# A two-dimensional LSTM on diagonals: recurrent products in fp32 on diagonals of 49 to 92 cells instead of 73 to 92

## The chip, the core and the metric

The kernel runs on one core of a Trainium2 chip. Its time is the device time of one execution in microseconds (us), the median of several executions. A profiled execution comes with it, from which all rows below are read. PE is the matrix engine TensorE (PEld is its weight load), DVE is VectorE, ACT is ScalarE, POOL is GpSimd, SP is SyncE.

## The reference

The input `x` has 4 images of 128 x 128 pixels with 128 channels. Two layers follow each other, each on the group-normalised input and each added to it. Layer 0 is a convolution with gates and a scan of 8 steps. Layer 1, which the change touches, is an LSTM that runs over both axes of the image: a cell at (row, column) needs the states of its upper and of its left neighbour.

```python
f0 = sigmoid(pf0 + h_u @ uf0)          # h_u: h of the upper neighbour
f1 = sigmoid(pf1 + h_l @ uf1)          # h_l: h of the left neighbour
hsum = h_u + h_l
it = sigmoid(pi + hsum @ ui)
ot = sigmoid(po + hsum @ uo)
cp = tanh(pc + hsum @ uc)
c = f0 * c_u + f1 * c_l + it * cp
h = ot * tanh(c)
```

The terms `pf0`, `pf1`, `pi`, `po`, `pc` are the normalised input times a 128 x 128 matrix of each gate, plus a bias.

## The kernel before

Stages 1 and 2 (the first 750 us or so) compute layer 0. Stage 3 (`stage3`) is the LSTM. Cells on one anti-diagonal depend only on the diagonal before, so stage 3 goes over 255 diagonals, which grow from 1 to 128 cells and shrink again to 1. A diagonal of n cells with more than 10 cells is done in two steps, images 0 and 1 and then images 2 and 3, so an operation of one step has 2n columns. The two pairs of images are independent chains that take turns on every engine. There are 490 steps; k is the number of a step.

Per step, every engine works in the order in which the program is written; there is no planner:

- PE: 4 (or 5) bias products (line 1131), 15 fp16 products of the input parts with the weights (`x_split`, line 1123: five gates, three products each of high and low halves), then the recurrent products.
- ACT: the sigmoid of f0, f1, i in one instruction (1207), the tanh of the candidate (1214), the sigmoid of o (1217), the rounding of a later step's input to fp16 (1193), in some steps a normalisation of one image's 8 rows for a later block (1188), then tanh of the cell state (1225).
- DVE: kept parts f0 * c_u and f1 * c_l (1248), new part (1259), sum of the kept parts (1253), cell (1266), low half of a later input (1232), then h, with what the next diagonal needs of it, before the next step's kept parts.
- POOL: stores of finished h rows with accumulation (1102), and clears. SP: loads of input rows.

The recurrent products have three forms, by the number m of cells of the diagonal that they compute:

1. Direct (11 to 72 cells): h is kept as a high and a low fp16 half (`h_split`, lines 1276 and 1297, beside the full h in `h_rows`, line 1285). PE makes 24 fp16 products: one neighbour for f0 and for f1, two for i, c and o, three products each. The 16 that need only the high half come first.
2. Whole (73 to 92 cells): DVE writes only h in fp32 (1285) and the sum of the two neighbours (`h_total`, 1307). PE makes 2 fp32 products on h (`h_rows`, 1144) for f0 and f1, and 3 on the sum (1148) for i, c, o.
3. Summed (over 92, and up to 10): high and low halves and their sum `hsum`; 6 + 9 fp16 products.

The form is chosen by three constants and these tests of step k, which concern the diagonal after it:

```python
def summed(k):
    d = steps[k][0] + 1
    return d < DIAGS and not MERGED < diagonal(d)[1] <= DIRECT

def whole(k):
    return summed(k) and DIRECT < diagonal(steps[k][0] + 1)[1] <= WHOLE

def rounded_product(k):
    return steps[k][0] + 1 < DIAGS and not summed(k)
```

Of the kernel before, what the change touches and what calls it, by code (L numbers as in the profile page):

```python
# [882 lines left out]
SPLIT_SLOTS = 4  # L883
AHEAD = 3
MERGED = 10
DIRECT = 72
WHOLE = 92
NARROW = 40
GRID = 1.5 * 2.0 ** 13
# [4 lines left out]
def diagonal(d):  # L894

    return max(0, d - (HW - 1)), HW - abs(HW - 1 - d)
# [16 lines left out]
def stage3(nc, prepared, ln, x2_last, out):  # L913
# [10 lines left out]
    with ExitStack() as ctx:  # L924
# [71 lines left out]
# [9 lines that stand above are left out]
# [455 lines left out]
```

## Time and profile before

| | us |
|---|---|
| median of 3 runs | 2022.56 (2021.89 to 2024.3) |
| the profiled execution | 2022.38 |
| its span, first to last instruction | 2020.6 |
| PE busy | 1838.8 (91% of the span) |
| DVE busy | 1666.1 (82%) |
| ACT busy | 1300.5 (64%) |
| POOL busy | 294.7 (15%) |

Busy time is the time in which at least one instruction of the engine runs. Matmuls overlap, each record lasting longer than the distance to the next, so a step's time on PE is read from the starts of its groups, and not from the durations. A fp32 product shows as two records with a weight load each, and a fp16 product as one. The timeline merges neighbouring instructions of one line into one row with a count.

### The profile page before, as it was taken

How to read it: one execution, taken by the hardware profiler on the slowest of the kernel's cores; microseconds unless marked ns; L12 is line 12 of the kernel's file. 1: busy time of each engine (PE TensorE's matmuls, PEld its weight loads, DVE VectorE, ACT ScalarE, POOL GpSimd, SP SyncE). 2: the span in 40 equal slices, each digit the busy share in tenths (PEclk: the TensorE clock that was granted, in tenths of full speed). 3: DMA queues.
4: the chain of work that ended last, by engine and by line, in shares of the span. 5: the costliest groups of instructions: out<-in, count | busy, mean ns of one | idle time of the engine just before them, and what ended most of it. 6: DMA issues, size and time to landing. Idle time of an engine off the chain costs nothing.

```text
span 2020.6 us, 50237 instructions
## 1 busy us (share of the span) xinstructions
PE 1838.8 (91%) x20185; PEld 1405.9 (70%) x20185; DVE 1666.1 (82%) x4904; ACT 1300.5 (64%) x2930; POOL 294.7 (15%) x386
## 2 busy tenths in 40 slices
PE   6999999998778865899999999999999999999984
PEld 2444444443323325899999989988899899999873
DVE  4899988886787775788887899999999987888874
ACT  2777676767314434777777767776666677777763
POOL 3344343442111111000000000000000000000000
PEclk9999999999899985899999999999999999999995
DMA  7677878664889978666434333333432344335445
GB/s 306 261 286 273 312 284 309 270 249 159 299 317 383 393 280 241 114 121 115 93 75 86 86 78 72 84 82 79 76 63 57 65 78 80 62 63 105 73 86 109
DMA packets 220091, 334.73 MB, mean 166 GB/s; under 512 B 134352, under 2 KB 171600, under 8 KB 215248
## 3 DMA queue, kind: packets, MB, share of 16 engines
q1 hardware_dynamic: 196048, 239.49, 35.5%
q0 software_dynamic: 16896, 66.85, 18.1%
q10 hardware_dynamic: 6912, 25.17, 3.1%
q8 instruction: 158, 2.59, 0.5%
q14 instruction: 77, 0.63, 0.1%
HBM read 188.68 MB, written 133.96 MB: 160 GB/s over the span
## 4 chain that ended last, share of the span: by engine, by line
PE 27%; DVE 26%; ACT 6%; issue 3%; POOL 0%; DMA 0%; SPq 0%; DVEq 0%; ACTq 0%
PE gates_ps L1123 19%; DVE ring L1248 5%; ACT tanh_c L1225 4%; DVE cell L1266 4%; DVE h_rows L1285 3%; PE gates_ps L1148 3%; DVE h_split L1297 3%; DVE kept_sum L1253 3%; DVE new L1259 3%; PE gates_ps L1131 3%; PE gates_ps L1144 2%; DVE h_split L1288 2%; DVE hsum L1312 2%; DVE h_split L1276 1%; ACT ring L1207 1%
## 5 line engine op out<-in xcount | busy, mean ns | idle before, releaser
L1123 PE MATMUL gates_ps<-x_split,gate_w_split 128*128 128x26 f16 (+48 forms) x7350 | 525.0, 222 | 12.8 <-issue 10.0
L1123 PEld LDWEIGHTS gates_ps<-x_split,gate_w_split 128*128 128x128 f16 x7350 | 457.7, 98 | 19.2 <-issue 10.6
L1123 PE MATMUL gates_ps<-h_split,gate_w_split 128*128 128x22 f16 (+44 forms) x6942 | 399.0, 208 | 42.6 <-DVE h_split L1288 23.1
L1123 PEld LDWEIGHTS gates_ps<-h_split,gate_w_split 128*128 128x128 f16 x6942 | 340.3, 98 | 60.4 <-DVE h_split L1288 25.0
L323 PE MATMUL conv_ps<-x_in,ring 128*128 128x512 f32 x768 | 343.4, 600 | 6.3 <-POOL x_in L302 6.2
L1225 ACT ACTIVATE tanh_c<-cell 128x36 f32<-128x36 f32 (+31 forms) x490 | 154.9, 316 | 287.3 <-DVE cell L1266 286.9
L1207 ACT ACTIVATE ring<-gates_ps,ps_scale 128x108 f32<-128x108 f32 (+31 forms) x490 | 286.6, 585 | 76.4 <-PE gates_ps L1123 49.0
L1248 DVE TENSOR_TENSOR ring<-ring,cell 128x72 f32<-128x72 f32 (+31 forms) x490 | 213.3, 435 | 65.4 <-ACT ring L1207 61.8
L323 PEld LDWEIGHTS conv_ps<-x_in,ring 128*128 128x128 f32 x768 | 142.0, 190 | 172.5 <-issue 163.2
L359 ACT ACTIVATE gate<-conv_ps 64x1024 f32<-64x1024 f32 x128 | 130.3, 1018 | 169.1 <-PE conv_ps L323 167.9
L1102 POOL DMA_DIRECT2D out<-h_rows x32 | 38.9, 1215 | 1196.1 <-DVE h_rows L1285 895.4
L1131 PE MATMUL gates_ps<-ones,gate_w_bias 65*128 65x28 bf16 (+62 forms) x2100 | 201.5, 219 | 5.3 <-DVE ones L1236 5.3
L428 DVE TENSOR_TENSOR prod<-conv_ps,gate 64x1024 f32<-64x1024 f32 x128 | 156.1, 1220 | 52.2 <-ACT gate L359 49.8
L1285 DVE TENSOR_TENSOR h_rows<-ring,tanh_c 128x36 f32<-128x36 f32 (+31 forms) x490 | 144.8, 296 | 55.7 <-ACT tanh_c L1225 46.2
L1217 ACT ACTIVATE ring<-gates_ps,ps_scale 128x36 f32<-128x36 f32 (+31 forms) x490 | 182.1, 372 | 0.0
L1214 ACT ACTIVATE cand<-gates_ps,gate_bias,ps_scale 128x82 f32<-128x82 f32 (+29 forms) x350 | 169.4, 484 | 0.0
L1123 PE MATMUL gates_ps<-hsum,gate_w_split 128*128 128x186 f16 (+42 forms) x1449 | 153.9, 250 | 7.1 <-DVE hsum L1312 1.9
L1266 DVE TENSOR_TENSOR cell<-kept_sum,new 128x36 f32<-128x36 f32 (+31 forms) x490 | 146.2, 298 | 16.8
L1131 PEld LDWEIGHTS gates_ps<-ones,gate_w_bias 65*128 65x128 bf16 x2100 | 142.0, 98 | 10.4 <-DVE ones L1236 5.4
L1123 PEld LDWEIGHTS gates_ps<-hsum,gate_w_split 128*128 128x128 f16 x1449 | 114.2, 98 | 42.4 <-DVE hsum L1312 37.2
L1253 DVE TENSOR_TENSOR kept_sum<-ring 128x36 f32<-128x36 f32 (+31 forms) x490 | 142.2, 290 | 0.7
L1259 DVE TENSOR_TENSOR new<-ring,cand 128x36 f32<-128x36 f32 (+31 forms) x490 | 142.2, 290 | 0.0
(135 smaller groups left out, 2541.3 us busy)
## 6 DMA issues: line engine op xcount, KB each, us to landing
out<-h_rows POOLq DMA_DIRECT2D x31, 2048.0 KB, 14.1
x_in<-x_tiles SPq DMA_DIRECT2D x24, 2312.0 KB, 9.0
conv_scratch<-soft SPq DMA_DIRECT2D x32, 1024.0 KB, 5.1
x_slot<-x_res SPq DMA_DIRECT2D x48, 512.0 KB, 7.7
ring<-conv_scratch SPq DMA_DIRECT2D x48, 512.0 KB, 6.2
x_slot<-x_tiles SPq DMA_DIRECT2D x8, 2312.0 KB, 9.0
ring<-toeplitz SPq DMA_DIRECT2D x32, 512.0 KB, 3.6
out<-skewed ACTq DMA_DIRECT2D x32, 512.0 KB, 7.2
```

The costliest lines, as they stand in the source:

```text
L323: mm = pe.matmul(conv_ps[m % CONV_RING][:, bb * TILES:(bb + 2) * TILES], toep[g % TOEP_SLOTS][:, c, right, :], rhs, start=(right == 0), st ...
L1123: return pe.matmul(gate_ps[g], w_split[:, w_half, part, GATES.index(g), :], rhs, start=start, stop=stop, skip_group_check=True)
L1131: pe.matmul(columns(ps[k % 2][:, PS_SLOT[g], :], k), w_bias[0:BIAS_ROWS, q * P:(q + 1) * P], columns(ones[0:BIAS_ROWS], k), start=(g != "f ...
L1207: act.activation(gates[s][:, 0:3, 0:cols], ps[s][:, 0:3, 0:cols], ACT.Sigmoid, scale=ps_scale[:, 0:1]).then_inc(act_done, 1)
L1214: act.activation(columns(cand[s], k), columns(ps[s][:, PS_SLOT["c"], :], k), ACT.Tanh, bias=bias[:, NSIG:NSIG + 1], scale=ps_scale[:, 0:1] ...
L1217: act.activation(columns(gates[s][:, 3], k), columns(ps[s][:, PS_SLOT["o"], :], k), ACT.Sigmoid, scale=ps_scale[:, 0:1]).then_inc(act_done, 1)
L1225: act.activation(packed(tanh_c[s], k), cell[d % 2][:, b0:b1, 1 + i0:1 + i0 + n], ACT.Tanh).then_inc(act_done, 1)
L1248: dve.tensor_tensor(packed(kept[k % 2], k), packed(gates[k % 2][:, 0:2], k), up_left, ALU.mult).then_inc(cell_done, 1)
L1253: dve.tensor_tensor(columns(kept_sum[k % 2], k), columns(kept[k % 2][:, 0], k), columns(kept[k % 2][:, 1], k), ALU.add).then_inc(cell_done, 1)
L1259: dve.tensor_tensor(columns(new[k % 2], k), columns(gates[k % 2][:, 2], k), columns(cand[k % 2], k), ALU.mult).then_inc(cell_done, 1)
L1266: dve.tensor_tensor(cell[d % 2][:, b0:b1, 1 + i0:1 + i0 + n], packed(kept_sum[k % 2], k), packed(new[k % 2], k), ALU.add).then_inc(cell_do ...
L1285: dve.tensor_tensor(h_here(k), o, t, ALU.mult).then_inc(h_done, H_STEP if whole(k) else 1)
```

## The change

One constant, the upper limit of the direct form, goes from 72 to 48:

```diff
@@ -883,7 +883,7 @@
 SPLIT_SLOTS = 4
 AHEAD = 3
 MERGED = 10
-DIRECT = 72
+DIRECT = 48
 WHOLE = 92
 NARROW = 40
 GRID = 1.5 * 2.0 ** 13
```

By the three tests above, the diagonals of 49 to 72 cells change from the direct form to the whole form. There are 24 lengths, each on the growing and on the shrinking flank, with two steps each: 96 steps. Each has 24 fp16 products fewer and 5 fp32 products more.

On PE, this is the first step that changes, the one that computes the growing diagonal of 49 cells (2 images, 98 columns). `h_split` is the pair of fp16 halves, `h_rows` the fp32 h, `h_total` the sum of neighbours, `gates_ps` the accumulators; a name in brackets is the semaphore waited for.

```order
 L1123 MATMUL gates_ps<-x_split,gate_w_split 128x98 [waits x_lo_ready]
 L1123 MATMUL gates_ps<-x_split,gate_w_split 128x98 x14
-L1123 MATMUL gates_ps<-h_split,gate_w_split 128x98 [waits h_done]
-L1123 MATMUL gates_ps<-h_split,gate_w_split 128x98 x15
-L1123 MATMUL gates_ps<-h_split,gate_w_split 128x98 [waits h_done]
-L1123 MATMUL gates_ps<-h_split,gate_w_split 128x98 x7
+L1144 MATMUL gates_ps<-h_rows,gate_w_full 128x98 [waits h_done]
+L1144 MATMUL gates_ps<-h_rows,gate_w_full 128x98
+L1148 MATMUL gates_ps<-h_total,gate_w_full 128x98 [waits sums_done]
+L1148 MATMUL gates_ps<-h_total,gate_w_full 128x98 x2
 L1131 MATMUL gates_ps<-ones,gate_w_bias 128x98 [waits act_done]
```

The products on the input in front and the bias products behind stay where they were; the waits for the high and for the low half have become one for h and one for the sum.

On DVE, at the same place, between the cell state of the last step of 48 cells that is handled so and the first kept parts of 49 cells (`ring` holds gates and kept parts):

```order
 L1266 TENSOR_TENSOR cell<-kept_sum,new 128x2x48
 L1232 TENSOR_TENSOR x_split<-x_slot,x_split 128x2x50
-L1276 TENSOR_TENSOR h_split<-ring,tanh_c 128x2x48
 L1285 TENSOR_TENSOR h_rows<-ring,tanh_c 128x2x48
+L1307 TENSOR_TENSOR h_total<-h_rows 128x2x49
 L1248 TENSOR_TENSOR ring<-ring,cell 128x2x98
-L1297 TENSOR_TENSOR h_split<-h_rows,h_split 128x2x48
 L1259 TENSOR_TENSOR new<-ring,cand 128x98
 L1253 TENSOR_TENSOR kept_sum<-ring 128x98
 L1266 TENSOR_TENSOR cell<-kept_sum,new 128x2x49
```

Two fp16 operations have gone and one fp32 sum has come, which stands ahead of the other pair's kept parts. ACT, POOL and SP issue the same instructions in the same order as before.

## Rows read from the trace of the kernel before

**Rows 1.** The page: granted TensorE clock, in tenths, in 40 slices.
```profile
PEclk9999999999899985899999999999999999999995
```

**Rows 2.** Windows: columns named in the first row; a clock of 1.00 is full.
```profile
core 0: us, PE busy (x) PEld busy (x) DVE busy (x) ACT busy (x) POOL busy (x), PEclk, DMA share, GB/s
749.64:807.67 58.03, 30.67 (x898) 27.93 (x899) 31.04 (x190) 26.09 (x125) 9.65 (x5) 0.50 0.78 210
916.37:1027.52 111.15, 111.15 (x2069) 111.12 (x2067) 93.43 (x387) 85.32 (x253) 3.59 (x3) 1.00 0.52 102
1737.62:1848.90 111.28, 111.28 (x2071) 111.28 (x2069) 93.44 (x383) 84.63 (x252) 5.88 (x6) 1.00 0.44 80
```

**Rows 3.** The chain that ended last, growing diagonals of 49 to 72 cells.
```profile
by line: PE gates_ps L1123 90.8%; PE gates_ps L1131 9.2%
```

**Rows 4.** Timeline of PE: start us, us, engine, line, operation, count.
```profile
919.11 1.23 PE L1123 MATMUL gates_ps<-h_split,gate_w_split 128*128 128x98 f16 x24
920.17 0.21 PE L1131 MATMUL gates_ps<-ones,gate_w_bias 65*128 65x100 bf16 x1
...
963.20 1.44 PE L1123 MATMUL gates_ps<-h_split,gate_w_split 128*128 128x120 f16 x24
964.48 0.32 PE L1131 MATMUL gates_ps<-ones,gate_w_bias 65*128 65x120 bf16 x3
...
1025.98 1.70 PE L1123 MATMUL gates_ps<-h_split,gate_w_split 128*128 128x144 f16 x24
1027.52 0.42 PE L1131 MATMUL gates_ps<-ones,gate_w_bias 65*128 65x146 bf16 x4
1027.77 1.13 PE L1123 MATMUL gates_ps<-x_split,gate_w_split 128*128 128x146 f16 x15
1028.74 0.71 PE L1144 MATMUL gates_ps<-h_rows,gate_w_full 128*128 128x146 f32 x4
1029.28 0.91 PE L1148 MATMUL gates_ps<-h_total,gate_w_full 128*128 128x146 f32 x6
1030.03 0.35 PE L1131 MATMUL gates_ps<-ones,gate_w_bias 65*128 65x146 bf16 x3
...
1134.97 0.82 PE L1144 MATMUL gates_ps<-h_rows,gate_w_full 128*128 128x184 f32 x4
1136.56 0.24 PE L1131 MATMUL gates_ps<-ones,gate_w_bias 65*128 65x184 bf16 x1
```

**Rows 5.** Narrow timelines: fp32 weight loads one and two, 4-column fp32 product.
```profile
1028.67 0.19 PEld L1144 LDWEIGHTS gates_ps<-h_rows,gate_w_full 128*128 128x128 f32 x1
...
1028.67 0.30 PEld L1144 LDWEIGHTS gates_ps<-h_rows,gate_w_full 128*128 128x128 f32 x2
...
37.83 0.17 PE L310 MATMUL mean_ps<-mv,all_ones 128*128 128x4 f32 x1
...
37.83 0.28 PE L310 MATMUL mean_ps<-mv,all_ones 128*128 128x4 f32 x2
```

**Rows 6.** Timeline of all engines, whole form at 75 cells, and one normalisation.
```profile
1042.59 0.32 DVE L1285 TENSOR_TENSOR h_rows<-ring,tanh_c 128x150 f32<-128x150 f32 x1 [0.51 <-ACT tanh_c L1225]
...
1043.17 0.47 DVE L1248 TENSOR_TENSOR ring<-ring,cell 128x300 f32<-128x300 f32 x1
...
1043.99 0.72 PE L1144 MATMUL gates_ps<-h_rows,gate_w_full 128*128 128x152 f32 x4
...
1044.90 0.32 DVE L1285 TENSOR_TENSOR h_rows<-ring,tanh_c 128x150 f32<-128x150 f32 x1 [0.23 <-ACT tanh_c L1225]
...
1046.45 0.99 ACT L1188 ACTIVATE xhat<-xhat,ln 128x704 f32<-128x704 f32 x1
...
1047.76 0.32 DVE L1285 TENSOR_TENSOR h_rows<-ring,tanh_c 128x152 f32<-128x152 f32 x1 [0.50 <-ACT tanh_c L1225]
```

**Rows 7.** Timeline of DVE, direct form at 49 cells.
```profile
918.95 0.25 DVE L1285 TENSOR_TENSOR h_rows<-ring,tanh_c 128x96 f32<-128x96 f32 x1
...
919.17 0.36 DVE L1248 TENSOR_TENSOR ring<-ring,cell 128x196 f32<-128x196 f32 x1
```

## The prediction

> **What bounds the kernel now.** I first read the busy shares and the clock over the span, then the windows of the two stretches that change, then the chain that ended last in one of them, then PE's timeline step by step, and last DVE's turn around a step.
>
> The stretches that change are the growing diagonals of 49 to 72 cells, 111.15 us, and the shrinking ones, 111.28 us. In both PE is busy for the whole window and DVE for 84% of it, and the clock granted to TensorE is 1.00, the full 2.4 GHz [rows 2]. The chain that ended last lies wholly on PE, 90.8% in the fp16 products and 9.2% in the bias products [rows 3]. So here the length of a step is what PE needs for its 4 + 15 + 24 products, and a microsecond taken from PE is a microsecond of the kernel, until another engine's turn becomes as long. The time of the other diagonals doesn't change.
>
> **What goes and what comes on PE.** In a step, I call R the time from the first recurrent product to the next step's first bias product. The rest of the step (bias and input products) stays. In the direct form R is 920.17 - 919.11 = 1.06 us at 49 cells, 964.48 - 963.20 = 1.28 at 60 and 1027.52 - 1025.98 = 1.54 at 72 [rows 4]. Between these I go in straight lines: 1.16 at 54, 1.39 at 65.
>
> In the whole form R is 1030.03 - 1028.74 = 1.29 us at 73 cells, and 1136.56 - 1134.97 = 1.59 at 92 [rows 4]. That is 0.0158 us for a cell. Ten records of 2n columns, each passed twice at 2.4 GHz, make 10 x 4n / 2.4 GHz = 0.0167 us a cell, so at these lengths the columns set it, less a short lead-in that shrinks. Drawn on to 72 cells it is 1.274, and to 65 cells 1.164.
>
> Whether the line goes on below 65 is the open size of this change. Each of the ten records has its own weight load, and the trace shows how fast such loads follow each other. Two fp32 loads together take 0.30 us where one takes 0.19, so the second starts 0.11 us after the first [rows 5]. That is when it had only to wait for the first. And a fp32 product of 4 columns, whose streaming is next to nothing, ends 0.28 us after its start where its first record ends after 0.17: again 0.11 us apart [rows 5]. So I take 0.110 us as the least distance of two records. The columns need 4n / 2.4 GHz + 0.002, which is 0.110 at 65 cells. Below 65 cells the nine distances no longer shrink; only the last record does (0.027 us down to 49 cells), and the lead-in grows by about half of that, since the input product that covers the first load gets shorter. So R is 1.163 at 64, 1.160 at 60 and 54 to within 0.005, and 1.155 at 49.
>
> The Trainium skill, page "TensorE: Matmul & The Clock Gate", sections "LDWEIGHTS (loading the stationary operand)" and "Weight-path perf modes", says that a weight load takes about the number of weight columns divided by 1.2 in ns, and that the fast load is not to be had for fp32. That is 107 ns here, a rule that speaks against fp32 products of few columns, and so against the lower part of this change. By the 107 ns in place of 110 the 9 distances of 64 steps would be 1.7 us shorter in all. The rows agree with it to within their rounding.
>
> **The sum.** R direct less R whole, per step:
> - 72 cells 1.54 - 1.274 = 0.266, 65 cells 1.39 - 1.164 = 0.226: 8 lengths, mean 0.246, 1.97 us
> - 64 cells 1.367 - 1.163 = 0.204, 60 cells 1.28 - 1.160 = 0.120: 5 lengths, mean 0.162, 0.81 us
> - 59 cells 0.10, 54 cells 0.00: 6 lengths, mean 0.05, 0.30 us
> - 53 cells -0.02, 49 cells 1.06 - 1.155 = -0.095: 5 lengths, mean -0.058, -0.29 us
>
> Together 2.79 us, times two steps and two flanks: 11.2 us less. The lengths under 54 lose a little over 1 us of what the others bring.
>
> **DVE and ACT.** DVE drops two fp16 operations and takes one fp32 sum. In the whole form at 75 cells one turn of DVE without slack, from h to the other pair's h, is 1044.90 - 1042.59 = 2.31 us, against 2.57 that PE takes per step there by its columns [rows 4, 6]. At 49 cells each operation is shorter: h 0.25 instead of 0.32, the kept parts 0.36 instead of 0.47 [rows 6, 7]. Five of the first kind in series, one of the second and a little of tanh bring the turn to 2.31 - 0.35 - 0.11 = 1.85 us, if anything 1.9. PE's step at 49 cells is 0.84 of bias and input products (1027.52 to 1028.74 is 1.22 at 73 cells [rows 4], and 19 x 2n / 2.4 GHz makes that 0.016 less a cell) + 1.155 = 2.0 us. So PE still has the longer turn, by 0.1 us, and the DVE work that is saved lies beside PE and is worth nothing.
>
> The sum `h_total` is a new step between h and the products of i, c, o. It is covered by the two products on h, four records of at least 0.11 us, against 0.3 us for the sum. For the products on h there is no longer a high half to start on, they wait for h. At 75 cells h was ready at 1042.91 and its products started at 1043.99, 1.08 us later [rows 6]. A round of one pair of images there is 2 x 2.57 us, so 4.06 without slack; at 49 cells it loses about 0.5 us by shorter DVE and ACT operations and 0.1 by closer records, and 3.5 us stands against 2 x 2.0. The slack stays near half a microsecond. What is queued behind PE's wait for h are the next pair's bias and input products, for which nobody waits as long as PE is the bound.
>
> So the change makes 2022.4 - 11.2 = 2011.2 us of the profiled execution's own time (1.8 us of it outside the span), and 2011.4 of the median of 2022.56. I say 2011.3.
>
> **Rivals.**
>
> *A. The weight load is no limit.* The line of 73 to 92 cells goes on to 49: R is 0.911 there and 1.085 at 60, the gains 0.149 and 0.195. The sum is 1.97 + 5 x 0.204 + 11 x 0.17 = 4.86, times 4 = 19.4 us, so 2003. For it: in all steps seen the distance follows the columns. Against: the 0.11 us of the two rows. 8%.
>
> *B. The least distance is that of the shortest fp32 records of this size,* (0.54 + 0.75) / 10 less the lead-in, 0.125 us at 73 cells [rows 4]. R stays 1.29 below 73 cells. Gains 0.25 at 72, 0.10 at 65, -0.01 at 60, -0.13 at 54, -0.23 at 49; the sum is 1.40 + 0.17 - 0.48 - 0.95 = 0.14, times 4 = 0.6 us, so 2022. Only the 4-column product speaks against it, and its ends are modelled. 5%.
>
> *C. DVE's turn decides in the steps with a normalisation.* The normalisation of 0.99 us sits ahead of tanh in ACT's queue, and h comes 0.27 us later for it (DVE waited 0.50 instead of 0.23 us for tanh) [rows 6]. At 49 cells two turns are then 3.7 to 3.8 + 0.27 = 4.0, as long as two steps of PE. It would have to eat the slack of half a microsecond over the four such diagonals in eight and not get it back in the other four. If all of 24 such diagonals lost 0.15 us the gain is 7.6, so 2015. 12%.
>
> *D. The clock falls, slower than before.* Where PE works in short bursts the granted clock is 0.50, 1.2 GHz: in the 58 us before 807.67 it was busy for 53% [rows 2]. At 49 to 54 cells the new products leave the array waiting for weights: ten records stream 0.82 us of 1.155. If the lower clock came in those 24 steps, of 2.0 us each, they would take 48 us more, and the time would be 2022 + 48 - 11 = 2059. It decides from 22 us at the lower clock on. Against it: the page shows 9 in all slices down to much shorter diagonals, the last excepted [rows 1], and the input products keep the array filled for 0.85 us of every step. 3%.
>
> *E. The form does not change or costs something that no row shows* (h that waits for a clear of POOL on the shrinking flank, where no high half can go ahead): 2 to 4 us of the gain. 4%.
>
> **Numbers.** The forecast has 68%, A 8, B 5, C 12, D 3, E 4. The range of 2006 to 2016 holds the forecast with the bounds of the distance (0.107 to 0.113 us moves it by 2 us each way), C and most of E; A, B and D lie outside. A difference of 0.2%, 4 us, is what a measurement of this kernel can tell from none. Faster by more: the forecast, A, C, E, so 0.91; within it: B and a rest, 0.06; slower: D, 0.03.
>
> **What would show it.** In the profile of the changed kernel the stretch of 49 to 72 cells is near 105.6 us on each flank, PE still fills it, and the chain there is all PE. At 72 cells R is 1.27, at 60 it is 1.16, at 49 it is 1.15, with the fp32 records 0.110 us apart from 65 cells down. R near 1.08 at 60 means A, 1.29 means B. C shows as waits of PE for `h_rows` in the steps with a normalisation, D as digits under 9 in the clock row. The forecast is wrong if the steps under 60 are set by something other than PE, or if PE's records there have another distance than 0.110.

## The result and the profile after

The changed kernel is faster. Its median is 2014.18 us in 6 runs (2010.84 to 2016.62) against 2023.43 for the kernel before (2021.89 to 2029.55), a ratio of 0.9946 with a 95% interval of 0.993 to 0.9963, so about 11 us; the two medians as they stand are 9.3 us apart. The profiled execution took 2010.84 us, against 2022.38 before and 2011.2 forecast for it. For the median 2011.3 was forecast, and it came out 2.9 us higher; the profiled execution was the fastest of the six. So the total agrees with the forecast only to within the spread of executions, and the finer comparison is that of the stretches below.

The page of the changed kernel, its span, busy times (us, share, instructions) and TensorE clock in tenths:

```profile
span 2009.0 us, 47549 instructions
PE 1826.9 (91%) x18841; PEld 1393.7 (69%) x18841; DVE 1654.8 (82%) x4808; ACT 1302.0 (65%) x2930; POOL 295.5 (15%) x386
PEclk9999999999799985999999999999999999999995
```

PE has 1344 records fewer, which is 96 x (24 - 10). From 804 us on the clock is at 9 in every slice but the last, as before [rows 1].

The windows of the two changed stretches, columns as in [rows 2]:

```profile
core 0: us, PE busy (x) PEld busy (x) DVE busy (x) ACT busy (x) POOL busy (x), PEclk, DMA share, GB/s
916.36:1021.92 105.56, 105.56 (x1396) 105.09 (x1394) 87.10 (x339) 85.31 (x254) 3.60 (x3) 1.00 0.54 106
1732.24:1837.75 105.51, 105.51 (x1394) 105.09 (x1392) 87.45 (x337) 84.90 (x253) 5.88 (x6) 1.00 0.45 84
```

111.15 and 111.28 us [rows 2] have become 105.6 and 105.5. (The second window of [rows 2] ends 0.2 us too late: by PE's first bias products that flank runs from 1737.61 to 1848.71, which is 111.10 us.) PE fills both windows as before, and the granted clock is 1.00. The chain that ended last in the first of them is again nothing but PE:

```profile
by line: PE gates_ps L1123 36.6%; PE gates_ps L1148 30.8%; PE gates_ps L1144 22.9%; PE gates_ps L1131 9.7%
```

PE's timeline at 49, 60 and 72 cells, where [rows 4] has the fp16 products (start, duration, line, shape, count):

```profile
919.30 0.65 PE L1144 MATMUL gates_ps<-h_rows,gate_w_full 128*128 128x98 f32 x4
919.78 0.83 PE L1148 MATMUL gates_ps<-h_total,gate_w_full 128*128 128x98 f32 x6
920.46 0.21 PE L1131 MATMUL gates_ps<-ones,gate_w_bias 65*128 65x100 bf16 x1
...
965.26 0.66 PE L1144 MATMUL gates_ps<-h_rows,gate_w_full 128*128 128x120 f32 x4
965.76 0.83 PE L1148 MATMUL gates_ps<-h_total,gate_w_full 128*128 128x120 f32 x6
966.43 0.27 PE L1131 MATMUL gates_ps<-ones,gate_w_bias 65*128 65x122 bf16 x2
...
1020.65 0.70 PE L1144 MATMUL gates_ps<-h_rows,gate_w_full 128*128 128x144 f32 x4
1021.19 0.90 PE L1148 MATMUL gates_ps<-h_total,gate_w_full 128*128 128x144 f32 x6
1021.92 0.29 PE L1131 MATMUL gates_ps<-ones,gate_w_bias 65*128 65x146 bf16 x2
```

R, from the first recurrent product to the next bias product, is 1.16, 1.17 and 1.27 us. The direct form had 1.06, 1.28 and 1.54. The group of six records lasts 0.83 us both at 98 and at 120 columns: below 65 cells the columns no longer count.

The time by stretches, both flanks together, is the sum of PE's steps, each from its first bias product to the next step's. "Stages 1, 2" is the time to the first step.

| us | stages 1, 2 | 1 to 32 cells | 33 to 48 | 49 to 52 | 53 to 64 | 65 to 72 | 73 to 92 | 93 to 128 |
|---|---|---|---|---|---|---|---|---|
| before | 758.4 | 196.2 | 115.8 | 31.34 | 107.66 | 83.25 | 224.40 | 485.7 |
| changed | 759.4 | 195.3 | 115.3 | 32.35 | 103.13 | 75.59 | 224.40 | 485.9 |
| difference | +1.0 | -0.9 | -0.5 | +1.01 | -4.53 | -7.66 | 0.00 | +0.2 |

The changed stretch gives 11.18 us back, and 11.2 was the forecast. The four steps of 53 cells take 8.24 us before and 8.25 after: there the two forms cost the same.

### The profile page after: what moved, and what is told of

Its sections match the earlier page's. It is cut to its first block, busy times and chain, and to the rows that moved or that the text cites. A ratio compares the mean times of both kernels' runs of the same rounds, so it can differ in the third digit from the quotient of the medians.

```text
span 2009.0 us, 47549 instructions
## 1 busy us (share of the span) xinstructions
PE 1826.9 (91%) x18841; PEld 1393.7 (69%) x18841; DVE 1654.8 (82%) x4808; ACT 1302.0 (65%) x2930; POOL 295.5 (15%) x386
## 4 chain that ended last, share of the span: by engine, by line
PE 28%; DVE 25%; ACT 5%; issue 2%; POOL 0%; DMA 0%; SPq 0%; DVEq 0%; ACTq 0%
PE gates_ps L1123 14%; PE gates_ps L1148 7%; PE gates_ps L1144 5%; DVE ring L1248 5%; ACT tanh_c L1225 4%; DVE cell L1266 4%; DVE h_rows L1285 3%; DVE h_split L1297 3%; DVE kept_sum L1253 3%; PE gates_ps L1131 3%; DVE new L1259 3%; DVE h_split L1288 2%; DVE hsum L1312 2%; DVE h_split L1276 1%; ACT ring L1207 1%
## 5 line engine op out<-in xcount | busy, mean ns | idle before, releaser
L1123 PE MATMUL gates_ps<-h_split,gate_w_split 128*128 128x40 f16 (+45 forms) x4638 | 258.9, 204 | 43.3 <-DVE h_split L1288 22.8
L1123 PEld LDWEIGHTS gates_ps<-h_split,gate_w_split 128*128 128x128 f16 x4638 | 212.0, 98 | 60.8 <-DVE h_split L1288 24.7
L1148 PE MATMUL gates_ps<-h_total,gate_w_full 128*128 128x98 f32 (+33 forms) x1056 | 160.9, 288 | 0.0
L1131 PEld LDWEIGHTS gates_ps<-ones,gate_w_bias 65*128 65x128 bf16 x2100 | 147.0, 98 | 12.4 <-DVE ones L1236 5.4
L1148 PEld LDWEIGHTS gates_ps<-h_total,gate_w_full 128*128 128x128 f32 x1056 | 143.9, 190 | 0.0
```

Of the source, the lines that this page charges most:

```text
L1123: return pe.matmul(gate_ps[g], w_split[:, w_half, part, GATES.index(g), :], rhs, start=start, stop=stop, skip_group_check=True)
L1131: pe.matmul(columns(ps[k % 2][:, PS_SLOT[g], :], k), w_bias[0:BIAS_ROWS, q * P:(q + 1) * P], columns(ones[0:BIAS_ROWS], k), start=(g != "f ...
L1148: pe.matmul(gate_ps[g], w_full[:, GATES.index(g), :], h_total[:, b0:b1, i0:i0 + n], start=False, stop=True, skip_group_check=True).then_in ...
```

## The experiments

All of them are edits of the changed kernel.

### 1. Half of the weight columns

```diff
- pe.matmul(gate_ps[g], w_full[:, GATES.index(g), :], cells,
+ pe.matmul(gate_ps[g][0:64], w_full[:, GATES.index(g), 0:64], cells,
```
and the same for the three products on `h_total`.

> The changed kernel, but each of the five fp32 products of the whole form uses only 64 of the 128 weight columns (lines 1144 and 1148), so the recurrent terms of the upper 64 channels are left out. Columns streamed, number of records and waits stay. Theory (below 65 cells a record waits for its own weight load): half the load, so the floor of 0.111 us between records goes away, they stand 4n/2.4 + 2 ns apart, 0.084 at 49 and 0.102 at 60 cells, and the lead-in of about 0.04 to 0.065 us before the second record goes too. R, from the first recurrent product to the next bias product, is then about 0.85 us at 49, 1.03 at 60 and 1.23 at 72 cells, against 1.158, 1.166 and 1.274. PE is then no longer the bound below about 62 cells: DVE's turn of 1.89 us at 49, 1.97 at 54 and 2.06 at 60 cells sets the step. Gain against the changed kernel about 6 us at 49 to 64 cells, 1.4 at 65 to 72, up to 3.6 at 73 to 92: near 2000 us. Rival (the 0.111 us is a fixed cost of a fp32 record, of its second pass or its issue, and not of the weights): records stay 0.111 us apart below 65 cells, R stays 1.16, the time stays near 2011.

It took 2036.68 us, a ratio of 1.0064 (1.0047 to 1.0081) to the kernel before, where about 2000 was expected: the time was missed altogether, though the distance of the records came out as the theory said. PE's timeline at 50 and at 72 cells:

```profile
919.42 0.35 PE L1131 MATMUL gates_ps<-ones,gate_w_bias 65*128 65x100 bf16 x4
919.61 0.83 PE L1123 MATMUL gates_ps<-x_split,gate_w_split 128*128 128x100 f16 x15
920.37 0.56 PE L1144 MATMUL gates_ps<-h_rows,gate_w_full 128*64 128x100 f32 x4
920.76 0.68 PE L1148 MATMUL gates_ps<-h_total,gate_w_full 128*64 128x100 f32 x6
921.37 0.31 PE L1131 MATMUL gates_ps<-ones,gate_w_bias 65*128 65x100 bf16 x3
...
1023.17 0.42 PE L1131 MATMUL gates_ps<-ones,gate_w_bias 65*128 65x144 bf16 x4
1023.43 1.10 PE L1123 MATMUL gates_ps<-x_split,gate_w_split 128*128 128x144 f16 x15
1024.47 0.70 PE L1144 MATMUL gates_ps<-h_rows,gate_w_full 128*64 128x144 f32 x4
1025.01 0.90 PE L1148 MATMUL gates_ps<-h_total,gate_w_full 128*64 128x144 f32 x6
1025.84 0.24 PE L1131 MATMUL gates_ps<-ones,gate_w_bias 65*128 65x146 bf16 x1
```

The six records last 0.68 us here, at 100 columns, against 0.83 at 98 columns in the changed kernel. Less one record of 0.25 us that is five distances of 0.086 us, and 4n / 2.4 GHz + 0.002 is 0.085. In the changed kernel it is 0.83 less one record of 0.27, 0.111 a distance. With half of the weights to load, the floor is gone: the columns set the distance again. So the floor is not a fixed cost of a fp32 record; it goes with the number of weight columns, and the load's own record shrinks with it, from 0.19 to 0.14 us. (The edit also halves the rows that a product writes, which no run separates from the load.) At 72 cells, where the columns had set the distance already, the same six last 0.90 as before.

What I had not seen is the change of shape. From the first input product to the first fp32 product it is 1023.43 to 1024.47 = 1.04 us, against 1019.71 to 1020.65 = 0.94 in the changed kernel, and from the first of the six to the next bias product 0.83 against 0.73. In this trace the weights of a 64-column product are not loaded while 128-column products still stream, nor the other way round. The weight loads at 50 cells show it:

```profile
919.84 0.45 PEld L1123 LDWEIGHTS gates_ps<-x_split,gate_w_split 128*128 128x128 f16 x9
920.37 0.36 PEld L1144 LDWEIGHTS gates_ps<-h_rows,gate_w_full 128*64 128x64 f32 x4
920.68 0.56 PEld L1148 LDWEIGHTS gates_ps<-h_total,gate_w_full 128*64 128x64 f32 x6
921.37 0.20 PEld L1131 LDWEIGHTS gates_ps<-ones,gate_w_bias 65*128 65x128 bf16 x4
```

The first fp32 load starts at 920.37 with its product, where in the changed kernel at 49 cells it starts at 919.26, 0.04 before (919.30). The first bias load starts at 921.37, also with its product. It is so in all steps of 50 to 92 cells: the first fp32 load starts 1 or 2 ns before its product, and in the changed kernel 42 to 78 ns before. Two such gaps of about 0.1 us in each of 176 steps cost more than the floor had: 241.1 instead of 224.4 us at 73 to 92 cells, 81.9 instead of 75.6 at 65 to 72, 107.2 instead of 103.1 at 53 to 64. Only at 49 to 52 cells is it ahead, 31.56 against 32.35.

### 2. Whole form from 53 cells

```diff
-DIRECT = 48
+DIRECT = 52
```

> Whole form from 53 instead of 49 cells (direct up to 52). In the traces the 16 steps of 49 to 52 cells take 31.34 us on PE in the kernel before and 32.35 in the changed one. Theory (a step's length is PE's work, and the least distance of fp32 records makes the lower end lose): they go back to 31.3 to 31.5 us, the steps of 53 cells and more stay at 103.1 (53 to 64) and 75.6 (65 to 72), so 1.0 us less than the changed kernel, 2010. Rival (the loss at 49 to 52 is a cost of changing the form, wherever the border is, such as the slack that is given up): the steps of 53 to 56 now show the loss of about 1 us, and nothing is gained.

One execution, 2011.04 us. The steps of 49 to 52 cells take 31.34 us, those of 53 to 64 take 103.19, those of 65 to 72 take 75.60. Nearly all of the loss at the lower end belongs to these diagonals and does not wander with the border. A small part, 0.06 to 0.1 us, does: the four steps of 53 cells, now the first of the whole form, take 8.31 us instead of 8.25, and in the changed kernel PE waits for h in the first step of 49 cells (its products start 0.05 us after h, and the step takes 2.10 us instead of 2.00). The whole span did not get shorter, 2009.3 us against 2009.0; the steps of 33 to 48 cells took 116.2 us instead of 115.3.

### 3. Whole form from 33 cells

```diff
-DIRECT = 48
+DIRECT = 32
```

> Whole form from 33 cells on (direct up to 32). Theory: R stays at 1.145 to 1.157 us however few the columns, bias and input products take 0.60 us at 33 and 0.81 at 48 cells, so a step is 1.76 at 33, 1.85 at 40 and 1.97 at 48 cells, against 1.61, 1.74 and 1.87 in the direct form. The 64 steps of 33 to 48 cells take 115.3 us in the changed kernel and should take about 121 to 122, less what stalls they absorb: 5 to 7 us slower than the changed kernel, 2016 to 2018. Rival (no least distance below 49 cells, or one that shrinks with the columns): PE would need 1.2 us at 33 cells and DVE's turn of 1.62 to 1.87 us would be the bound, the same time as in the direct form within 1 us.

2018.22 us, a ratio of 0.9964 (0.9951 to 0.9977), against 0.9946 of the changed kernel. In the profile the steps of 33 to 48 cells take 120.0 us instead of 115.3, so 4.7 us more, where 5 to 7 were expected. PE's timeline at 33 cells:

```profile
864.07 0.32 PE L1131 MATMUL gates_ps<-ones,gate_w_bias 65*128 65x66 bf16 x5
864.22 0.63 PE L1123 MATMUL gates_ps<-x_split,gate_w_split 128*128 128x66 f16 x15
864.69 0.63 PE L1144 MATMUL gates_ps<-h_rows,gate_w_full 128*128 128x66 f32 x4
865.17 0.83 PE L1148 MATMUL gates_ps<-h_total,gate_w_full 128*128 128x66 f32 x6
865.84 0.23 PE L1131 MATMUL gates_ps<-ones,gate_w_bias 65*128 65x68 bf16 x2
```

R is 865.84 - 864.69 = 1.15 us, and the six records last 0.83 us at 66 columns as at 98 and 120. The floor is flat down to 66 columns. The steps of 1 to 32 cells, which this edit doesn't touch, are 5.1 us longer in this profile (200.4 against 195.3); why was not tried.

### 4. One more operation on DVE

```diff
   dve.tensor_tensor(h_total[:, b0:b1, j0:j0 + m], up, left, ALU.add).then_inc(sums_done, 1)
+  dve.tensor_tensor(spare[:, 0:(b1 - b0) * m].rearrange("p (b n) -> p b n", b=b1 - b0), up, left, ALU.add)
```

> The changed kernel with one more operation on DVE in each step of the whole form: the sum of neighbours is made a second time into a tile that nobody reads, right behind the first (line 1307). It adds 0.18 us to DVE's turn at 49 cells, 0.20 at 60, 0.22 at 72. Prediction's claim (DVE's work lies beside PE with 0.1 us of slack a step, what it saves is worth nothing): the turn would be 2.07 at 49 against PE's 2.00, 2.17 + normalisation at 54 against 2.07, 2.27 at 60 against 2.17, 2.34 at 64 against 2.23, 2.49 at 72 against 2.47. So by the numbers of the traces the slack is less than one operation, and 0.07 to 0.10 us a step should be lost below 68 cells: 96 steps, 6 to 7 us slower than the changed kernel, 2017 to 2018, and nothing at 76 cells and more. Rival (slack of the two chains takes it up, or the additional operation overlaps with a wait for tanh): 0 to 2 us.

2022.69 us in 10 runs, a ratio of 0.9989 (0.9979 to 0.9998), above the whole interval of the changed kernel: most of the gain is gone. The profiled execution is 9.2 us longer than that of the changed kernel. The stretches are 33.48 (+1.1), 108.95 (+5.8), 76.84 (+1.3) and, at 73 to 92 cells, 224.40 (0). Together that is 8.2 us more in the changed stretch, where 6 to 7 were expected; 53 cells on the growing and 54, 61 and 62 on the shrinking flank stand out with 0.5 to 0.8 us each. All engines at 60 cells (lines are one or two higher than in the changed kernel):

```profile
965.55 0.28 DVE L1267 TENSOR_TENSOR cell<-kept_sum,new 128x118 f32<-128x118 f32 x1
965.79 0.95 PE L1124 MATMUL gates_ps<-x_split,gate_w_split 128*128 128x120 f16 x15
966.27 0.28 DVE L1286 TENSOR_TENSOR h_rows<-ring,tanh_c 128x118 f32<-128x118 f32 x1 [0.24 <-ACT tanh_c L1226]
966.59 0.28 DVE L1308 TENSOR_TENSOR h_total<-h_rows 128x120 f32<-128x120 f32 x1
966.61 0.70 PE L1145 MATMUL gates_ps<-h_rows,gate_w_full 128*128 128x120 f32 x4
966.79 0.28 DVE L1309 TENSOR_TENSOR spare<-h_rows 128x120 f32<-128x120 f32 x1
966.99 0.40 DVE L1249 TENSOR_TENSOR ring<-ring,cell 128x240 f32<-128x240 f32 x1
967.81 0.28 DVE L1267 TENSOR_TENSOR cell<-kept_sum,new 128x120 f32<-128x120 f32 x1
967.82 0.38 PE L1132 MATMUL gates_ps<-ones,gate_w_bias 65*128 65x122 bf16 x4
```

h ends at 966.55 and its products start at 966.61: PE now waits for DVE. The distance is below 0.07 us in all 64 steps of 49 to 64 cells and in 15 of the 32 of 65 to 72, where the changed kernel has 0.85 us as the median of all 96. DVE's turn, from cell to cell, is 967.81 - 965.55 = 2.26 us, against the 2.17 us that PE takes for a step of 60 cells in the changed kernel (966.43 - 964.26 in its timeline). The operation in between takes 966.99 - 966.79 = 0.20 us of DVE. Without it the turn is 2.06, which leaves 0.11 us of slack, as much as had been worked out, and half of what one operation costs. (PE reads as busy nevertheless, since its last record of each kind is drawn 0.2 to 0.3 us long.)

This is one operation more than the new form has. It isn't the DVE work of the old form, which the trace of the kernel before shows at the same 60 cells, in the direct form:

```profile
963.85 0.28 DVE L1266 TENSOR_TENSOR cell<-kept_sum,new 128x118 f32<-128x118 f32 x1
...
964.50 0.28 DVE L1276 TENSOR_TENSOR h_split<-ring,tanh_c 128x118 f16<-128x118 f32 x1 [0.17 <-ACT tanh_c L1225]
964.70 0.27 DVE L1285 TENSOR_TENSOR h_rows<-ring,tanh_c 128x118 f32<-128x118 f32 x1
965.12 0.41 DVE L1248 TENSOR_TENSOR ring<-ring,cell 128x240 f32<-128x240 f32 x1
...
966.14 0.28 DVE L1266 TENSOR_TENSOR cell<-kept_sum,new 128x120 f32<-128x120 f32 x1
```

The turn is 966.14 - 963.85 = 2.29 us, but 965.12 - 964.70 = 0.42 of it lies between h in fp32 and the kept parts, where the operation just before took DVE 0.20 (964.70 - 964.50). The other 0.22 is mostly waiting for the gates. Without it the old turn is about 2.07 us; it may be 2.12, since at 49 to 54 cells the same distance is still 0.22 to 0.23 us where the operation before took 0.18 to 0.19. This is an estimate from the rows. It is under the 2.17 us of PE and hardly above the 2.06 of the whole form. The old form has one operation more, but the sum of neighbours starts 966.59 - 966.27 = 0.32 us after h, and the operation that follows the first half of h in the old form only 0.20. At 49 to 53 cells no estimate is needed: with the old DVE work the four steps of 49 cells took 7.62 us and those of 53 took 8.24, and in the whole form they take 8.10 and 8.25.

### 5. Input products between the fp32 products

```diff
+ late = x_products[-4:] if before[k] is not None and whole(before[k]) else []
  for g, cells in zip(("f0", "f1"), neighbours(before[k])):
      pe.matmul(gate_ps[g], w_full[:, GATES.index(g), :], cells, start=False, stop=True, ...)
+     one_late()
...
  for g in ("i", "c", "o"):
      pe.matmul(gate_ps[g], w_full[:, GATES.index(g), :], h_total[...], start=False, stop=True, ...)
+     if g != "o": one_late()
```

> The changed kernel with the last four of the 15 fp16 input products of a whole-form step moved in between its five fp32 products, one behind each of the first four; the same 24 products in all. Theory (a weight load can run only one product ahead, beside the stream of the product just before it, and takes 0.109 to 0.111 us in fp32): each fp16 product in between covers only its own 0.044 us (49 cells) to 0.080 (92 cells) of the next fp32 load, so behind it the distance is 0.111 again, and its own input costs nothing less elsewhere. Per place 0.084 + 0.111 instead of 0.111 + 0.044 at 49 cells, 0.102 + 0.111 instead of 0.111 + 0.054 at 60, 0.122 + 0.111 instead of 0.122 + 0.063 at 72, 0.155 + 0.111 instead of 0.155 + 0.080 at 92: four places make 0.16, 0.19, 0.19 and 0.13 us a step longer, 176 steps, about 30 us: near 2041. Rival (loads run ahead freely, and only their throughput of 0.107 us each in fp32 and 0.027 in fp16 counts): the product in between fills the time in which the array waits for weights, a step gets 0.07 to 0.12 us shorter below 64 cells and stays the same above, near 2006.

2046.53 us in one execution. PE's timeline at 49 cells:

```profile
922.48 0.65 PE L1123 MATMUL gates_ps<-x_split,gate_w_split 128*128 128x98 f16 x11
922.97 0.42 PE L1151 MATMUL gates_ps<-h_rows,gate_w_full 128*128 128x98 f32 x2
923.23 0.21 PE L1123 MATMUL gates_ps<-x_split,gate_w_split 128*128 128x98 f16 x1
923.27 0.42 PE L1151 MATMUL gates_ps<-h_rows,gate_w_full 128*128 128x98 f32 x2
923.54 0.21 PE L1123 MATMUL gates_ps<-x_split,gate_w_split 128*128 128x98 f16 x1
923.58 0.42 PE L1156 MATMUL gates_ps<-h_total,gate_w_full 128*128 128x98 f32 x2
```

From one fp32 product to the next it is 0.30 to 0.31 us with a fp16 product in between (922.97, 923.27, 923.58). The theory has 0.084 + 0.111 + 0.111 = 0.306, and free running ahead, by the rival's figures, would have 2 x 0.107 + 0.027 = 0.24. The step takes 2.17 us at 50 cells, 2.40 at 61, 2.66 at 72 and 3.23 at 92, against 2.00, 2.20, 2.465 and 3.10: +0.17, +0.20, +0.20, +0.13, where 0.16, 0.19, 0.19 and 0.13 were expected. Over 49 to 92 cells it is 467.0 instead of 435.5 us, so 31.6 us for an expected 30. The other 4 us are outside (3.1 of them in stages 1 and 2). So in this kernel a weight load runs ahead by one product only, beside the stream just before it.

### 6. Whole form from 65 cells

```diff
-DIRECT = 48
+DIRECT = 64
```

> Whole form from 65 cells, so only the part of the change in which columns set the distance of fp32 records. Theory: the 32 steps of 65 to 72 cells go from 83.25 to 75.6 us on PE, those of 53 to 64 stay at 107.7 and those of 49 to 52 at 31.3, so 7.7 us less than the kernel before: 2014.7 of a profiled 2022.4, a ratio of 0.996, and 3.5 us more than the changed kernel. Rival (each flank of the change has an effect on its neighbours through slack or DMA timing): the stretches outside 65 to 72 cells differ from the kernel before by more than 1 us together.

2016.82 us, a ratio of 0.9959 (0.9944 to 0.9974). The steps of 65 to 72 cells take 75.59 us, those of 53 to 64 take 107.66 and those of 49 to 52 take 31.35, the latter two as in the kernel before to 0.01 us. The eight longest lengths alone bring 7.7 of the 11.2 us, and the changed stretches are independent of each other. Outside of them this profiled execution is 1.5 us longer than that of the kernel before, more than the rival's 1 us; 1.4 of it lies in stages 1 and 2, which take 759.8 us and run before any step that the edit touches.

### 7. Whole form from 53 cells, timed

> The same kernel as the second experiment (whole form from 53 cells), now timed, since it is the best of the borders by the traces. Theory: 1.0 us less than the changed kernel, a ratio to the kernel before of 0.994, which timing can't tell from the 0.9946 of the changed kernel; the stretch of 49 to 52 cells is again 31.3 to 31.5 us. Rival (the 1 us comes back elsewhere): stage 3 as a whole, 1249.6 us in the changed kernel, isn't shorter.

2012.73 us in 4 runs, a ratio of 0.9932 (0.9914 to 0.9951). The interval holds that of the changed kernel, 0.9946, so timing doesn't tell the two apart. In the profile 49 to 52 cells are again at 31.35, 53 to 64 at 103.18, 65 to 72 at 75.59. The rest of this profiled execution was longer: 761.4 us to the first step instead of 759.4, 197.7 at 1 to 32 cells instead of 195.3, 116.7 at 33 to 48 instead of 115.3. So stage 3 as a whole was not shorter in this execution (1252.4 us against 1249.6), nor in the second experiment (1249.7); what was longer was in diagonals that the edit doesn't touch. Both profiles with this border have 33 to 48 cells at 116.2 to 116.7 us, against 115.3; whether that comes from the edit is open. It is the best border by the stretches that the edit touches, by 1.0 us, and the times don't tell it apart.

## Why the prediction was right

**The bound.** Right. PE fills both windows and the whole chain, so what PE saved in these steps is what the kernel saved, 11.18 us by the sum of steps. That this agrees with 11.2 to 0.02 us is luck: the parts are off by 0.1 to 0.2 us each, in both directions.

**The upper part, by the columns.** The forecast had 1.97 times 4, 7.9 us, for 65 to 72 cells. It was 7.66, and the sixth experiment has it alone.

**The floor.** R was forecast at 1.16 at 60 and 1.155 at 49 cells and is 1.17 and 1.16. Of the 0.81 + 0.30 us for 54 to 64 cells, times 4 = 4.4 (with 53 cells 4.36), 4.53 came. The two rows [rows 5] were enough to fix it before anything of this size had run: 0.110 was taken, 0.111 is measured. The first, third and fifth experiments show what it is. With half of the weight columns the distance goes to 0.086 us, which the columns set (first); it does not move down to 66 columns (third), and shorter streams in front don't hide it (fifth). The rule of the Trainium skill that was weighed, about 107 ns for 128 weight columns with no fast load for fp32 (page "TensorE: Matmul & The Clock Gate", sections "LDWEIGHTS (loading the stationary operand)" and "Weight-path perf modes"), gives nearly the same; the 0.111 us of the records decide.

**The lower end.** The forecast had 49 to 53 cells lose 0.29 us, times 4 = 1.2 us. 49 to 52 cells lost 1.01 us. The second experiment takes it back in these steps.

**DVE.** The slack of 0.1 us a step between DVE's turn and PE's was right: 0.11 at 60 cells. The prediction called the saved DVE work "worth nothing", and nothing measured refutes that: by the estimate above the old DVE work makes a turn of 2.07 to 2.12 us at 60 cells, so PE at 2.17 would still have had the longer turn, and at 49 to 53 cells the old steps themselves were no longer than the new ones. No run joins the old DVE work to the new PE work, so above 53 cells this stays an estimate. What the prediction didn't say is how near the edge the change stands. The fourth experiment adds one operation of 0.2 us, twice the slack, and loses 8.2 of the 11.2 us. The steps of 53 to 64 cells are then even slower than before the change, 108.95 us against 107.66, while those of 65 to 72 keep 6.4 of their 7.7 us.

**The slack of h.** It was to stay near half a microsecond. In the changed kernel the products on h start 0.85 us after h as the median of the 96 steps, and 0.4 us or more in all but five. These are the first three steps of the growing flank, 0.05, 0.21 and 0.33 us, and the two of 54 cells on the shrinking one, 0.23 and 0.31, right after DVE has waited for POOL. Only in the very first did PE stand, for 0.1 us.

**The rivals.** A (no floor, 2003) and B (0.125 us) fall to R at 60 cells, 1.17 and not 1.08 or 1.29. C fell too: in the steps with a normalisation h comes later, but PE doesn't wait. Rows of the changed kernel at 60 cells:

```profile
965.29 0.88 ACT L1188 ACTIVATE xhat<-xhat,ln 128x576 f32<-128x576 f32 x1
...
966.47 0.29 DVE L1285 TENSOR_TENSOR h_rows<-ring,tanh_c 128x120 f32<-128x120 f32 x1 [0.47 <-ACT tanh_c L1225]
```

DVE stood 0.47 us for tanh, and these steps of PE are 2.168 us long, the same as its neighbour of this diagonal. The slack between the two takes it up. D fell to a clock of 1.00. E, a cost from POOL's clears, is not seen either: in the first step of a block on the shrinking flank DVE waits up to 0.7 us for POOL, and PE's two steps there (55 cells) are 2.10 us each, as the rising flank's are.

## What to carry to other kernels

Below some number of columns a product costs its weight load and no longer its columns; a fp32 product here has two loads of 0.111 us, so five of them cost 1.15 to 1.17 us from 130 columns down to 66, and 24 fp16 products are cheaper below about 106 columns. Read that floor from the trace before the change: from the starts of two loads in a row, and from the distance of the ends of the shortest products. When work leaves the engine that is the bound, work out the turn of the next engine with its own old and new work: here one more operation of 0.2 us a step, on an engine that was busy for 83%, took back most of the gain. Take the turn from the distances of the starts, without the waits: a new operation that stands behind the result of the one before cost 0.32 us, where one that doesn't need it cost 0.20.

## What the runs showed of the hardware that was not expected

A change between 128 and 64 weight columns costs about 0.1 us each way, since the first load of the new shape starts only when the products of the old one have streamed (first experiment). And a fp16 product between two fp32 products does not fill the wait for weights: with four of them moved there a step was 0.13 to 0.20 us longer (fifth experiment).
